# Two slots of a delta-rule loop round in one block with named waits, and no state product in the last chunk

## The chip, the cores and the metric

The kernel runs on one core of a Trainium2 chip. The metric is device time in microseconds (us), the median of several executions; it was 3731.39 us before the change. Five engines work side by side: TensorE (PE in the rows, its weight loads PEld), VectorE (DVE), ScalarE (ACT), GpSimd (POOL) and SyncE (SP), which here issues every DMA. They meet only through semaphores: an instruction adds to one when it is done, and another engine waits until it has reached a number.

## The reference

Two layers: a Mamba-like mixer and a ternary feed-forward, then a gated delta rule with 16 key heads and 32 value heads (two value heads per key head) and a second feed-forward. The change touches only the delta rule. For each of 2 sequences of 1024 tokens and each head, over chunks:

```python
attn = -(einsum('BHJLA,BHJMA->BHJLM', kbj, kj) * decay)     # strictly lower part
attn = fori_loop(1, chunk, correction_step, attn) + eye      # a triangular solve
v_corr = attn @ vbj ;  k_cd = attn @ (kbj * exp(gj))
def chunk_step(st, j):
    intra = where(upper1, 0, einsum('BHLA,BHMA->BHLM', qc, kc) * dm)
    v_new = vc - kcd @ st
    out_c = exp(gc) * (qc @ st) + intra @ v_new
    st = st * exp(gc_last) + (kc * exp(gc_last - gc)).T @ v_new
    return st, out_c
```

The queries, keys and values come from a projection, a causal convolution of four taps and a silu; the output is gated with silu(z), normalised by its root mean square and projected.

## The kernel before

The kernel takes chunks of 128 tokens, so a sequence has eight (`NC`). Its unit of work is a **slot** (`slot`), one call for one sequence `b` and one key head `h`. In a full slot four jobs of different heads run interleaved:

- **scan**: the eight chunks of head `h`, sequence `b`, one after the other. Chunk `c` multiplies the keys with the state (L1139), DVE makes `rest` (L1416), PE multiplies it with the solved triangle `TT` (L1159), ACT copies the result twice (`Und`, scaled, L1285, and `Un`, L1288), PE makes the addition to the state (L1175, the state product) and the output (L1165, L1178), DVE updates the state `S` (L1432) and the gated output `y` (L1440). `gate` (L1097) makes z for the next chunk.
- **follow**: prepares the other sequence `o` for the next slot. ACT takes silu of k, q, v (L1260) and squares; PE sums the squares of k and q (`norm`, L1110), the k sums into bank 0, the q sums into a spare bank "nq"; DVE makes scales from them (L1448 to L1457, L1463, L1386). `gram` (L1104) makes key products, and DVE weighs them into `E` in two halves (L1376; the second half in chunk 1). Then SP stores the diagonal blocks of `E` (L948), reads them back in another layout (L953), and POOL solves 32x32 triangles in 62 dependent steps (L1052, L1056). SP stores the result (L968) and reads it back twice (`TTc` L973, `TT` L976). In chunk 6 DVE transposes `TTc` (L1490), and PE grows the inverse to 64 and 128: x32 (L1219), y32 (L1229, L1231), x64 (L1245), t64 (L1253), which ends the slot.
- **conv**: the projections of the next head (`piece`, L1088, four matmuls per stage k, v0, v1, q) and their taps on DVE (L1367). It also loads the decay rows `G` and takes their exponential on ACT (L1350, chunk 7).
- **past** and the second half of scan's output: squares (L1263), root mean square on DVE (`rms`, L1391, L1393, then a first guess of the inverse root, L1386), refinement and scaling on POOL (L1009 to L1024), transposes and the output projection (L1117, L1128).

Each engine's order is written by hand as one loop over the chunks. Each slot is a stage of its own: a block with 50 semaphores that start at zero, and behind it a barrier of all engines that clears them (`stage`; the barrier is L66). The program runs two slots ahead, then a hardware loop of 15 rounds with two full slots each (b = 0, then b = 1), and three slots behind. In what follows slot A is the one with b = 0, right behind the loop's back edge, and slot B the one with b = 1, behind the barrier between two slots of a round.

Two places in the order matter below. In chunk 0 the four `piece` matmuls of the first stage stand behind the k sums and wait until DVE has read them from bank 0, because both use that bank. In chunk 4 DVE runs `rms` for the first half of y, behind ACT's square, before it comes to `rest` of chunk 5:

```python
if scan and c == 4:
    rms(first + 1, t.var[:, :])
    dve.wait_ge(var_ready, first + 1)
    guess(t.rstd[:, :], t.var[:, :]).then_inc(guessed, 1)
```

Of the kernel before, what the change touches and what calls it, by code (L numbers as in the profile page):

```python
# [21 lines left out]
I32 = mybir.dt.int32  # L22
ALU = mybir.AluOpType
# [3 lines left out]
P = 128  # L27
# [854 lines left out]
def slot(nc, k, banks, t, a, x, b, h, scan=False, follow=False, conv=False, past=False, load_wo=False, load_w=False):  # L882
# [3 lines left out]
    o = 1 - b  # L886
    hn = h if b == 0 else (h + 1 if h is not None else None)
    hc = h + 1 if h is not None else None

    names = []  # L890
    for c in range(NC):
        if scan:
            if c == 0:
                names.append("z0")
            if c < NC - 1:
                names.append(f"z{c + 1}")
        names += {0: ["nq"] if follow else [],
                  1: ["vt0", "vt1"] if follow else [],
                  2: (["vt2", "vt3"] if follow else []) + (["pyt0", "pyt1"] if past else []),
                  3: ["po0", "po1"] if past else [],  # L900
                  4: ["kt0", "kt1"] if follow else [],
                  6: (["yt0", "yt1"] if scan else []) + (["x32"] if follow else []),
                  7: (["y32"] if follow else []) + (["o0", "o1"] if scan else [])
                  + (["x64a", "x64b", "t64a", "t64b"] if follow else [])}.get(c, [])
    at = {n: i for i, n in enumerate(names)}
    spare = lambda n: banks[6 + at[n] % 2]
# [9 lines left out]
    with stage(nc, "spare_ready", "free6", "free7",  # L916
               "keys_seen", "rest_ready", "news", "decayed", "news_moved", "state_add", "state_ready", "outs", "gated",
               "z_moved", "silu_done", "squared", "norms", "norms_read", "scales", "grams", "E_ready", "PT_ready",
               "mine_ready", "taps_ready", "ngc_ready", "rows_in", "decay_in", "qe_ready", "masked", "G_ready",
               "product", "started", "chained", "tapped", "blocks_out", "blocks_in", "seed_in", "solve_step",  # L920
               "back_out", "back_in", "turned", "y_moved",
               "y_squared", "y_summed", "var_ready", "guessed", "roots", "newton", "y_normed", "wo_in", "w_in") as (
            block, spare_ready, free6, free7,
            keys_seen, rest_ready, news, decayed, news_moved, state_add, state_ready, outs, gated,
            z_moved, silu_done, squared, norms, norms_read, scales, grams, E_ready, PT_ready,
# [5 lines left out]
        given = lambda n: free[at[n] % 2]  # L931
        moved = lambda eng, n: eng.wait_ge(given(n), at[n] // 2 + 1)
        STEPS = 2 * (S32 - 1)
        first = 1 if past else 0
        first_guess = 1 if follow or past else 0

        @block.sync
        def _(sp):
            if follow:
                sp.dma_start(qe(o).rearrange("p c r l -> p c (r l)"),  # L940
                             a.rows[1, o, :, bass.ds(R * hn, R), :].rearrange("c r l -> c (r l)").partition_broadcast(P)
                             ).then_inc(decay_in, 16)
                sp.dma_start(t.inv[:, :], a.seed).then_inc(seed_in, 16)
                for q in range(NB32):
                    rows = slice(q * S32, (q + 1) * S32)
                    if q == 0:
                        sp.wait_ge(E_ready, NC)
                    sp.dma_start(a.blocks[q].rearrange("u j i -> j u i"),  # L948
                                 units(t.E[:, :, :, :])[rows, :, rows]).then_inc(blocks_out, 16)
# [767 lines left out]
```

## Time and profile before

| | |
|---|---|
| median of 3 executions | 3731.39 us (3729.07 to 3738.69) |
| the profiled execution's own time | 3726.74 us |
| its span, first to last instruction | 3724.7 us |
| PE, DVE, ACT, POOL busy | 2984.3, 1945.2, 1345.6, 1404.2 us |
| mean granted clock of TensorE | 0.887 of full speed |

The span is what the rows below are measured in; 2.0 us lie around it. Busy shares are averages over the whole program. The delta loop is the stretch from about 705 to 3494 us.

### The profile page before, as it was taken

To read this page: it belongs to the slowest core of one execution; us is meant where nothing else is said; L and a number is where in the kernel's file an instruction comes from. 1 tells how busy PE (TensorE), PEld (TensorE's weight loads), DVE (VectorE), ACT (ScalarE), POOL (GpSimd) and SP (SyncE) were. 2 spreads that over 40 slices of the span, in tenths; PEclk is the share of its full clock that TensorE was granted. 3 is DMA by queue.
4 is the path that set the end of the run, shared out by engine and by line. 5 is a ranking of instruction groups with operands and counts; after the bars stand their busy time and mean duration, and the time that the engine had idled before them with its cause. 6 is when DMAs were issued, how large, how long until landed. Compare 5 with 4: busy or idle time off the path is not lost. (4 is left out here: it accounts for less than half of the span.)

```text
span 3724.7 us, 52734 instructions
## 1 busy us (share of the span) xinstructions
PE 2984.3 (80%) x18654; PEld 2088.3 (56%) x18654; DVE 1945.2 (52%) x3978; ACT 1345.6 (36%) x2601; POOL 1404.2 (38%) x3211
## 2 busy tenths in 40 slices
PE   6778565688888888888888888888888888887687
PEld 3444442566666666666666666666666666666333
DVE  5454543455555555555555555555555555553323
ACT  4332322333333344434443333433433334433211
POOL 0110212444444444444444444544454444443100
PEclk8778776799999999999999999999999999998889
DMA  1110002222232232322332233222233222221000
GB/s 42 40 30 10 24 14 37 51 46 57 47 59 48 58 53 46 52 46 51 50 61 46 53 53 52 46 52 49 57 51 60 48 50 52 46 52 35 1 24 23
DMA packets 377392, 164.50 MB, mean 44 GB/s; under 512 B 278016, under 2 KB 360832, under 8 KB 376704
## 3 DMA queue, kind: packets, MB, share of 16 engines
q1 hardware_dynamic: 377216, 161.80, 23.4%
q8 instruction: 154, 2.52, 0.3%
q14 instruction: 22, 0.18, 0.0%
HBM read 134.75 MB, written 19.66 MB: 41 GB/s over the span
## 5 line engine op out<-in xcount | busy, mean ns | idle before, releaser
L1088 PE MATMUL psum<-x,d_w 128*128 128x512 f32 x1024 | 507.2, 626 | 112.9 <-DVE d_cv L1367 51.8
L1285 ACT ACTIVATE d_Und<-psum,d_sc 128x128 f32<-128x128 f32 x512 | 159.9, 363 | 799.8 <-PE psum L1159 799.5
L1052 POOL TENSOR_TENSOR d_prod<-d_inv,d_blk 128x126 f32<-128x126 f32 (+22 forms) x992 | 349.5, 352 | 119.0 <-DMA d_blk<-blocks 43.7
L1056 POOL TENSOR_TENSOR d_inv<-d_inv,d_prod 128x126 f32<-128x126 f32 (+22 forms) x992 | 364.2, 367 | 77.8
L1097 PE MATMUL psum<-d_wz,x 128*128 128x256 f32 x1024 | 306.9, 428 | 90.6 <-PEq L66 90.6
L1088 PEld LDWEIGHTS psum<-x,d_w 128*128 128x128 f32 x1024 | 187.8, 198 | 294.3 <-issue 164.8
L1432 DVE SCALAR_TENSOR_TENSOR d_S<-d_S,d_mine,psum 128x128 f32<-128x128 f32 x384 | 116.1, 344 | 397.1 <-PE psum L1175 397.1
L1159 PE MATMUL psum<-d_rest,d_TT 128*128 128x128 f32 x896 | 180.1, 331 | 175.3 <-DVE d_rest L1416 172.3
L997 POOL COPY d_taps<-d_taps_all 128x16 f32 (+1 forms) x32 | 6.3, 196 | 785.8 <-issue 394.2
L1159 PEld LDWEIGHTS psum<-d_rest,d_TT 128*128 128x128 f32 x896 | 139.3, 219 | 272.9 <-DVE d_rest L1416 258.4
L1274 ACT ACTIVATE d_z<-psum 128x256 f32<-128x256 f32 x256 | 97.8, 382 | 504.2 <-PE psum L1097 504.2
L1097 PEld LDWEIGHTS psum<-d_wz,x 128*128 128x128 f32 x1024 | 197.5, 214 | 113.4 <-issue 94.4
L1128 PE MATMUL psum<-d_yq,d_wo 128*128 128x512 f32 x520 | 249.4, 614 | 9.1 <-DVE d_TT L1497 8.3
L1367 DVE SCALAR_TENSOR_TENSOR d_cv<-psum,d_taps,d_cv 128x1023 f32<-128x1023 f32 (+2 forms) x192 | 244.9, 1276 | 20.3 <-ACT d_cv L1316 17.9
L1416 DVE SCALAR_TENSOR_TENSOR d_rest<-psum,d_mine,d_V 128x128 f32<-128x128 f32 x448 | 135.7, 344 | 156.7 <-PE psum L1139 156.7
L1175 PE MATMUL psum<-d_Und,d_K 128*128 128x256 f32 x512 | 199.7, 477 | 21.0 <-ACT d_Und L1285 20.9
L1009 POOL TENSOR_TENSOR d_spare<-d_roots 128x24 f32<-128x24 f32 x102 | 22.9, 225 | 497.9 <-DVE d_roots L1386 492.6
L1178 PEld LDWEIGHTS psum<-d_Un,d_PT 128*128 128x128 f32 x1024 | 182.9, 223 | 21.3
L1178 PE MATMUL psum<-d_Un,d_PT 128*128 128x128 f32 x1024 | 179.2, 304 | 0.0
L1440 DVE SCALAR_TENSOR_TENSOR d_y<-psum,d_iq,d_z 128x256 f32<-128x256 f32 x256 | 122.9, 480 | 95.6 <-PE psum L1175 84.1
L1165 PE MATMUL psum<-d_S,d_qe 128*128 128x128 f32 x896 | 162.2, 312 | 0.0
L1128 PEld LDWEIGHTS psum<-d_yq,d_wo 128*128 128x128 f32 x520 | 95.3, 193 | 118.8 <-issue 81.0
(290 smaller groups left out, 6182.7 us busy)
## 6 DMA issues: line engine op xcount, KB each, us to landing
d_G<-rows SPq DMA_DIRECT2D x32, 1024.0 KB, 13.8
d_qe<-rows SPq DMA_DIRECT2D x32, 1024.0 KB, 12.3
d_blk<-blocks SPq DMA_DIRECT2D x64, 256.0 KB, 3.8
d_w<-in_w_heads SPq DMA_DIRECT2D x17, 512.0 KB, 3.5
d_inv<-seed SPq DMA_DIRECT2D x32, 256.0 KB, 12.5
blocks<-d_E SPq DMA_DIRECT2D x128, 64.0 KB, 2.1
solved<-d_inv SPq DMA_DIRECT2D x64, 128.0 KB, 2.9
d_TTc<-solved SPq DMA_DIRECT2D x128, 64.0 KB, 2.3
```

What stands on the lines that cost most here:

```text
L1052: pool.tensor_tensor(prod, T[:, 0:m, j:j + 1].to_broadcast([P, m, w]), mid(A[:, j, j + 1:], m), ALU.mult).then_inc(solve_step, 1)
L1056: pool.tensor_tensor(T[:, 0:m, j + 1:], T[:, 0:m, j + 1:], prod, ALU.add).then_inc(solve_step, 1)
L1088: mm = pe.matmul(wide[:, j * W:(j + 1) * W], t.w[:, kt, w * P:(w + 1) * P], x[:, kt, b * L + j * W:b * L + (j + 1) * W], start=kt == 0, st ...
L1097: mm = pe.matmul(pair(out), x[:, kt, b * L + c * C:b * L + (c + 1) * C], t.wz[:, kt, :], start=kt == 0, stop=kt == KT - 1)
L1128: mm = pe.matmul(out[:, :], t.wo[:, r, i * P:(i + 1) * P], t.yT[:, r, :], start=r == 0, stop=r == R - 1)
L1159: mm = pe.matmul(banks[3][:, r * P:(r + 1) * P], TT(b)[:, c * R + r, :], rest[:, r * P:(r + 1) * P], start=True, stop=True)
L1165: pe.matmul(banks[4][:, r * P:(r + 1) * P], qe(b)[:, c, r, :], t.S[:, r, :], start=r == 0, stop=False)
L1175: pe.matmul(pair(banks[2]), K(b)[:, c, :], t.Und[:, p, :], start=True, stop=True).then_inc(state_add, 1)
L1178: mm = pe.matmul(banks[4][:, r * P:(r + 1) * P], PT(b)[:, c, r, :], t.Un[:, p, r * P:(r + 1) * P], start=c == 0 and r == 0, stop=r == R - 1)
L1285: ins = act.activation(t.Und[:, p, r * P:(r + 1) * P], banks[3][:, r * P:(r + 1) * P], ACT.Copy, scale=sc(b)[:, 2, c, r:r + 1])
L1367: dve.scalar_tensor_tensor(out=out[:, j:], in0=wide[:, 0:L - j], scalar=t.taps[:, s, TAPS - 1 - j:TAPS - j], in1=out[:, j:], op0=ALU.mult, ...
L1416: ins = dve.scalar_tensor_tensor(out=t.rest[:, r * P:(r + 1) * P], in0=banks[2][:, r * P:(r + 1) * P], scalar=t.mine[:, b, NUPTO, c, r:r + 1],
```

## The change

Instead of one stage per slot, the two slots of a loop round are put into one block; the two slots ahead of the loop share one, the three behind it share one. No barrier stands between them any more. Semaphores are not cleared between the slots of a block: each slot knows the counts that the slots before it leave (`z`), and adds them to its own. Where a slot reuses a buffer that the one before it still reads, a wait on the earlier slot's count is added (`since`). Four other edits come with it: the k sums go into a spare bank "nk" in place of bank 0; the first stage's `piece` matmuls in chunk 0 are spread (two right behind `gate(0)`, ahead of the scan's first product, one ahead of the k sums, one ahead of the q sums); `rms` of the first half moves on DVE from chunk 4 to chunk 5; and chunk 7 of the scan makes neither `Und` nor the state product, which nobody reads.

```diff
+    for b, h, on in todo:
+        plan.append(Step(plan[-1] if plan else None, b, h, **on))
+    def since(eng, sem, n):
+        if n > 0:
+            eng.wait_ge(sem, n)
...
             if follow:
+                since(sp, outs, z["outs"])
                 sp.dma_start(qe(o)...)
...
+            if follow:
+                since(pool, rest_ready, z["rest_ready"])
+                pool.tensor_copy(mine(o), ...)
             if conv:
+                since(pool, tapped, z["tapped"])
+                since(pool, G_ready, z["G_ready"])
...
             for c in range(NC):
+                if c == 0:
+                    since(pe, w_in, z["w_in"])
                 if scan and c == 0:
                     gate(0)
+                if conv and c == 0:
+                    piece(0, 0)
+                    piece(0, 1)
...
+                if scan and c == 0:
+                    since(pe, free6, (it.before.uses + 1) // 2 if before else 0)
+                    since(pe, free7, it.before.uses // 2 if before else 0)
                 rest = V(b)[:, 0, :] if c == 0 else t.rest[:, :]
...
-                if scan:
+                if scan and c < NC - 1:
                     pe.wait_ge(decayed, z["decayed"] + c + 1)
                     pe.matmul(pair(banks[2]), K(b)[:, c, :], t.Und[:, p, :], start=True, stop=True).then_inc(state_add, 1)
...
+                if conv and c == 0:
+                    piece(0, 2)
                 if follow and c == 0:
-                    norm(banks[0], ...).then_inc(norms, 1)
+                    out = take("nk")
+                    norm(out, ...).then_inc(spare_ready, 1)
                 if conv and c == 0:
-                    for i in range(4):
-                        piece(0, i)
+                    piece(0, 3)
...
                 if follow and c == 0:
+                    since(act, keys_seen, z["keys_seen"])
+                    since(act, tapped, z["tapped"] - 3)
                     silu(0, key(o), t.ck[:, :])
...
+                if scan and c < NC - 1:
                     for r in range(R):
                         ins = act.activation(t.Und[...], ...)
...
+                if c == 0:
+                    since(act, spare_ready, before.uses if before else 0)
...
-                if scan and c == 4:
+                if scan and c == 5:
                     rms(first + 1, t.var[:, :])
...
         with nc.Fori(0, HEADS - 1, hint_back_edge=True) as h:
-            step(0, h, scan=True, follow=True, conv=True, past=True, load_wo=True)
-            step(1, h, scan=True, follow=True, conv=True, past=True, load_w=True)
+            run((0, h, dict(load_wo=True, **all_on)), (1, h, dict(load_w=True, **all_on)))
```

## Rows read from the trace of the kernel before

**Rows 1.** One line, L1429: durations in ns, first and last start; one per scanning slot.
```profile
L1429 DVE COPY d_S<-psum x32: 423/424/426, 712.6 to 3448.2; 128x256 f32<-128x256 f32 x32
```

**Rows 2.** Waits of PE, 700 to 3400 us: total us, times, longest us.
```profile
PE psum L1159 <- DVE d_rest L1416: 159.3, 93, 4.2
PE psum L1097 <- PEq L66: 88.4, 31, 3.6
```

**Rows 3.** Timeline of PE, start of slot A: start, us, what [idle before].
```profile
1064.66 2.07 PE L1097 MATMUL psum<-d_wz,x 128*128 128x256 f32 x4 [3.48 <-PEq L66]
...
1072.27 3.70 PE L1088 MATMUL psum<-x,d_w 128*128 128x512 f32 x8 [0.26 <-DVE d_sums L1448]
```

**Rows 4.** Timeline of PE, start of slot B.
```profile
1151.54 1.10 PE L1097 MATMUL psum<-d_wz,x 128*128 128x256 f32 x4 [2.28 <-PEq L66]
...
1153.90 1.16 PE L1104 MATMUL psum<-d_key 128*128 128x128 f32 x8 [0.81 <-ACT d_key L1260]
...
1156.64 1.84 PE L1110 MATMUL psum<-ones,d_E 128*128 128x1 f32 x16
1158.74 5.40 PE L1088 MATMUL psum<-x,d_w 128*128 128x512 f32 x8 [0.26 <-DVE d_sums L1448]
```

**Rows 5.** Timeline of PE, slot B, chunks 5 to 7.
```profile
1204.55 1.22 PE L1159 MATMUL psum<-d_rest,d_TT 128*128 128x128 f32 x4 [4.08 <-DVE d_rest L1416]
...
1211.31 1.98 PE L1088 MATMUL psum<-x,d_w 128*128 128x512 f32 x4 [1.82 <-DVE d_cv L1367]
...
1225.86 1.22 PE L1175 MATMUL psum<-d_Und,d_K 128*128 128x256 f32 x2
```

**Rows 6.** Timeline of DVE, slot B, chunks 4 to 6.
```profile
1202.28 1.22 DVE L1391 TENSOR_REDUCE d_ss<-d_yq 128x8 f32<-128x1024 f32 x1 [3.64 <-ACT d_yq L1263]
...
1217.29 2.12 DVE L1490 STREAM_TRANSPOSE d_Tc<-d_TTc 32x512 f32<-32x512 f32 x3
```

**Rows 7.** Timeline of DVE, first slot behind the loop (no conv).
```profile
3370.18 2.16 DVE L1376 SCALAR_TENSOR_TENSOR d_E<-psum,d_sc,d_G 128x128 f32<-128x128 f32 x8
...
3416.96 2.13 DVE L1490 STREAM_TRANSPOSE d_Tc<-d_TTc 32x512 f32<-32x512 f32 x3 [6.53 <-DMA d_TT<-solved]
```

**Rows 8.** Timeline of SP: the last reads back, slot A, then slot B.
```profile
1123.47 2.08 SPq L976 DMA_DIRECT2D d_TT<-solved  x4
...
1210.51 2.08 SPq L976 DMA_DIRECT2D d_TT<-solved  x4
```

**Rows 9.** DMA issues: KB each, median us from issue to landing.
```profile
d_TT<-solved SPq DMA_DIRECT2D x128, 64.0 KB, 2.4
```

**Rows 10.** Timeline of DVE, slot A, chunks 1 and 6.
```profile
1079.12 2.16 DVE L1376 SCALAR_TENSOR_TENSOR d_E<-psum,d_sc,d_G 128x128 f32<-128x128 f32 x8 [0.28 <-PE psum L1104]
...
1129.51 2.12 DVE L1490 STREAM_TRANSPOSE d_Tc<-d_TTc 32x512 f32<-32x512 f32 x3
```

**Rows 11.** Timeline of ACT, start of slot B.
```profile
1151.49 1.28 ACT L1260 ACT_TABLE_LOAD   x1 [1.02 <-PEq L66]
1152.79 1.06 ACT L1260 ACTIVATE d_key<-d_ck 128x1024 f32<-128x1024 f32 x1
```

**Rows 12.** Timeline of DVE, slot B, chunks 0 and 1.
```profile
1158.52 0.17 DVE L1448 TENSOR_SCALAR d_sums<-psum 128x8 f32<-128x8 f32 x1 [1.94 <-PE psum L1110]
...
1165.85 0.17 DVE L1463 TENSOR_SCALAR d_sums<-psum 128x8 f32<-128x8 f32 x1 [3.02 <-PE psum L1110]
...
1167.28 2.16 DVE L1376 SCALAR_TENSOR_TENSOR d_E<-psum,d_sc,d_G 128x128 f32<-128x128 f32 x8 [0.28 <-PE psum L1104]
```

**Rows 13.** Opening of slot A: window, us, busy us by engine (x), clock, DMA, GB/s.
```profile
1064.70:1068.10 3.40, 3.40 (x14) 3.03 (x15) 0.00 (x0) 2.42 (x4) 0.33 (x3) 0.56 0.50 107
```

**Rows 14.** Timeline of POOL, slot B: y scaled, behind the solve.
```profile
1208.35 1.90 POOL L1024 TENSOR_TENSOR d_y<-d_y,d_rstd 128x1024 f32<-128x1024 f32 x1
```

**Rows 15.** Stretches of two solves: PE, PEld, DVE, ACT, POOL busy, clock, DMA.
```profile
649.70:676.80 27.10, 15.50 (x44) 7.47 (x42) 11.41 (x18) 4.32 (x5) 22.32 (x63) 0.84 0.24 39
1177.90:1205.00 27.10, 21.76 (x105) 14.79 (x104) 15.66 (x38) 8.21 (x16) 22.29 (x63) 0.99 0.22 36
```

More of the change, by code:

```diff
@@ L879, in _ @@
             sp.wait_ge(rows_stored, 64)
[L882 to L891, printed above, removed]
-        if scan:
[L893 to L906, printed above, removed]
+SEMAPHORES = (
+    "keys_seen", "rest_ready", "news", "decayed", "news_moved", "state_add", "state_ready", "outs", "gated",
+    "silu_done", "squared", "scales", "grams", "E_ready", "PT_ready",
+    "mine_ready", "taps_ready", "ngc_ready", "rows_in", "decay_in", "qe_ready", "masked", "G_ready",
+    "product", "started", "chained", "tapped", "blocks_out", "blocks_in", "seed_in", "solve_step",
+    "back_out", "back_in", "turned", "y_moved",
+    "y_squared", "y_summed", "var_ready", "guessed", "roots", "newton", "y_normed", "wo_in", "w_in")
@@ L1093, in gate @@
-            def gate(c):
-                out = take(f"z{c}")
-                for kt in range(KT):
-                    mm = pe.matmul(pair(out), x[:, kt, b * L + c * C:b * L + (c + 1) * C], t.wz[:, kt, :],
-                                   start=kt == 0, stop=kt == KT - 1)
-                mm.then_inc(spare_ready, 1)
-            def gram(half, rhs):
-                for c in range(4 * half, 4 * half + 4):
-                    mm = pe.matmul(cut(banks[5], c % 4), cut(key(o), c), cut(rhs, c), start=True, stop=True)
-                mm.then_inc(grams, 1)
@@ L1107, in norm @@
-            def norm(out, s):
-                for c in range(NC):
-                    mm = pe.matmul(out[:, c:c + 1], cut(s, c), k.ones[:, 0:1], start=True, stop=True)
-                return mm
-            def turn(name, parts):
-                out = take(name)
-                for i, m in enumerate(parts):
-                    mm = pe.transpose(cut(out, i), m, k.ident[:, :])
-                mm.then_inc(spare_ready, 1)
-            def turn_y(name, half, i):
-                turn(name, [t.y[:, half, 2 * i + c, r * P:(r + 1) * P] for r in range(R) for c in range(2)])
@@ L1371, in weigh @@
-            def weigh(half, f, out, ready):
-                dve.wait_ge(grams, (1 if f else 3) + half)
-                for c in range(4 * half, 4 * half + 4):
-                    for r in range(R):
-                        ins = dve.scalar_tensor_tensor(out=out[:, c, r, :], in0=cut(banks[5], c % 4),
-                                                       scalar=t.sc[:, o, f, c, r:r + 1], in1=t.G[:, c, r, :],
-                                                       op0=ALU.mult, op1=ALU.mult)
-                    if f:
-                        ins.then_inc(ready, 1)
-                if not f:
-                    ins.then_inc(ready, 1)
```

1093 lines of the change are left out of this document (598 added, 495 removed).

## The prediction

> **What bounds the kernel now.** I read the views from the coarse to the fine. A scanning slot takes 88.24 us on average: 31 slots lie between the first and the last start of one instruction that each slot has once, (3448.2 - 712.6) / 31 [rows 1]. So 32 slots are most of the time, and 15 rounds of two slots are where a change to the slot's order pays. Next I asked what PE waits for in them [rows 2]. The two largest groups are waits for `rest` from DVE, 159.3 us, and the barrier between slots, 88.4 us in 31 waits, 2.85 us each. The timelines show both. Behind the back edge PE stands 3.48 us, so slot A begins at 1064.66 - 3.48 = 1061.18 [rows 3]; between A and B it stands 2.28 us, so B begins at 1149.26 [rows 4] and A lasts 88.08 us. The largest wait for `rest` is 4.08 us, in chunk 5 [rows 5]: DVE stood 3.64 us for ACT's square, then reduced it, and only then came to `rest` [rows 6].
>
> A third thing must be read, though PE hardly waits for it now: the solve. From the second `weigh` of E a chain leads over DMA, POOL and DMA to the transposes of chunk 6. In the slot behind the loop, which has no taps, DVE waits for it 6.53 us: from 3370.18 + 2.16 = 3372.34 to 3416.96, a chain of 44.6 us [rows 7]. In a full slot DVE begins the transposes with no idle time before them. The last of four reads is issued some 0.5 us before the row's end and lands 2.4 us later [rows 8, 9], at 1127.45 in A and 1214.5 in B; the transposes begin at 1129.51 and 1217.29 [rows 10, 6]. So the solve has 2.1 us of slack in A and 2.8 us in B. Whatever the other edits gain ahead of chunk 6 beyond that slack counts only as far as the second `weigh` also comes earlier.
>
> **The opening of slot B.** With the barrier gone, PE goes on at 1149.26. It has the gate (1.10 us [rows 4]), two pieces (half of 3.70 us at full clock, 1.85 [rows 3]) and the first product with `TT` (0.6, half of the 1.22 at half clock in [rows 5]), until 1152.8. `gram` then waits for the first silu. ACT was free 1.02 us before its table load [rows 11]; the load is still needed, so silu ends at 1152.79 + 1.06 - 1.02 = 1152.83. `gram` starts at 1152.85 instead of 1153.90, 1.05 us earlier. From its start to the end of the k sums PE took 1156.64 + 1.84 - 1153.90 = 4.58 us; the third piece now stands in between, 0.93 us. The k sums end at 1158.36, and DVE reads them at 1158.4 instead of 1158.52 [rows 12]. So of the boundary's 2.28 us almost nothing is left at this point. The gain comes behind it: from reading the k sums to the second `weigh` DVE took 8.76 us, 3.02 and 0.28 of them waiting for the q sums and a `gram` that stood behind four pieces [rows 12]. With one piece left there, the q sums end at 1158.36 + 0.93 + 1.84 = 1161.1, before DVE comes to them (1158.4 + 4.31). That leaves 5.46 us of work: the second `weigh` starts at 1163.86 instead of 1167.28, **3.4 us earlier**.
>
> **The opening of slot A.** Here the barrier stays, and the pieces cost. The gate takes 2.07 us instead of 1.10, since PE has come from an idle stretch at a granted clock of 0.56, that is mostly 1.2 GHz, until 1068.1 [rows 3, 13]. Two pieces behind it take between 1.85 us (full clock) and 3.7 (half); 1.4 us at half and the rest at full make 2.55. `gram` then starts near 1069.6, the k sums end 4.58 + 0.93 later at 1075.1, and the second `weigh` starts 5.46 later at 1080.56, not at 1079.12 [rows 10]: **1.4 us later** (0.7 to 2.6 by the bounds).
>
> **`rms` behind chunk 5's taps.** `rest` no longer waits for the square: it can start when PE has multiplied the keys, 4.08 us before 1204.55. The product moves by some 3.4 us and, with no idle time before it, needs about 0.6 instead of 1.22 us [rows 5]. The taps then end about 4.1 us earlier, PE does its two pieces (1.98), and the next product starts 3.7 us earlier, since DVE now puts 1.6 us of `rms` between the taps and `rest` of chunk 6. What is late next is POOL: the guess of the inverse root comes some 8.3 us behind the keys' product, that is 4.8 us later than now against it; POOL stands until then with its solve done, and then needs, as it did from the solve's end at 1205.0 to 1210.25, some 5.3 us to refine and scale [rows 14, 15]. PE wants that y for its transposes just then. I cost this at nothing, since the transposes of the solve come later still; without that cover it is up to 1 us. Main path alone would then reach chunk 6 at -3.4 - 0.3 - 3.7 = -7.4 us in B and +1.4 - 0.3 - 3.7 = -2.6 us in A.
>
> **The solve takes over.** Its landing moves with the second `weigh`: B from 1214.5 to 1211.1, A from 1127.45 to 1128.9. Both are later than the main path, so they set the transposes: 6.2 us earlier in B, 0.6 us in A. Most of what `rms` frees goes into a wait of DVE for the read-back.
>
> **Chunk 7.** Without the state product PE saves 1.0 us where it runs at half clock as in [rows 5] (1.22 less the overlap; 0.45 at full clock), and the copy `Un` that the output needs comes sooner. I take 1.0 per slot.
>
> **The added waits.** SP's wait before the `qe` load needs the last output of the slot before, which PE makes some 10 us before a slot ends (1227 [rows 5] in a slot that ends near 1149.26 + 88.24), so in B the two loads go out some 12 us earlier than now; nothing is queued behind them but the stores of `E`. PE's wait before the first product needs DVE's last copy, which starts at the slot's end, and PE has 2.9 us of gate and pieces before it. POOL's copies stand behind ACT's exponentials (1.2 us behind the end), and POOL has nothing else until the guess. The k sums' new bank adds a turn between two banks that were free. All of these I take as nothing: the cover is named, and each would cost at most what is left of the 2.28 us.
>
> **The sum.** B -7.2, A -1.6, together -8.8 us. In this B the pieces fell into half clock (5.40 us instead of the 3.70 in A [rows 3, 4]), so 1.7 us of the 3.02 that DVE waited need not be there in every B; I take off 0.5 (between 0 and 1.7) and have -8.3 per round, -125 in 15 rounds. Outside the loop: one opening ahead of it (3 us), two boundaries behind it (4.6), `rms` in the last scanning slot, which has no solve (3.3), one state product (1.0): -12. The profiled execution, 3726.74 us with 2.0 of it outside its span, would take 3590; the median shown is 4.65 above that execution, so the forecast is 3731.39 - 137 = **3594 us**.
>
> **The rivals.**
> First, the solve does not take over, because its stores or reads come sooner than I think. For it: the chain was 44.6 us in one slot [rows 7], 45.1 and 46.2 in B and A. Against it: even 44.6 leaves A's landing behind its main path. Then the main path sets both slots, -7.4 - 2.6 - 2.0 + 0.5 = -11.5 per round: 3731 - 173 - 12 = 3546 us.
> Second, the change does not do what it says: the named waits bring the boundary back, one engine standing for another at B's opening. For it: ACT's exponentials, table load and silu stand in one line there in any case [rows 11]. Against it: nothing else ends later than 1.2 us behind the slot. B's chain then gains 1.1 instead of 3.4: -4.9 in B, -6.0 per round with A and the correction, 3634 us.
> Third, on the other side: POOL's solve, now on the path that sets the end, gets longer because DVE's work lies more densely beside it. It took 27.1 us with 11.41 us of DVE beside it and 27.1 with 15.66, at 22.32 and 22.29 us of POOL's own work [rows 15], which speaks against it. It decides from 4.15 us per slot, 15% of 27.1; at 30% it costs 8.1, net 4 in 30 slots, less the 12 outside: near 3840 us.
> The Trainium skill (GPSIMD Engine Reference, section Key points) has a rule that speaks for this third rival: GpSimd shares its SBUF interfaces with VectorE and contends with VectorE instructions that have two SBUF inputs or run in a 2-port mode. By that rule alone the denser slot would be the slower one; this trace does not agree so far, the two solves being equal with 4.25 us more of DVE beside one.
>
> **How the numbers follow.** A difference of 0.3%, 11 us, is about what a measurement of this kernel can tell from none. The likeliest case (0.54) is the sum, 3594 us, with 3575 to 3630 from its own bounds: A's opening 0.7 to 2.6 instead of 1.4, times 15, and chunk 7 at 0.45 instead of 1.0, times 31. The main-path case has 0.17 (3546), the returning boundary 0.18 (3634), the stretched solve 0.11, of which 0.04 lie within 0.3% and 0.07 beyond. That gives faster 0.89, same 0.04, slower 0.07. The range of 3540 to 3660 us takes in the first three cases with their bounds.
>
> **What would show it.** Right: no idle time of PE before B's gate, 3.48 us still before A's; no DVE wait for ACT's square in chunk 4; DVE's transposes waiting 1 to 2 us for the read-back in both slots, and PE with them; the second `weigh` starting 14.6 us behind B's start and 19.4 behind A's (18.0 and 17.9 now); the solve still 27.1 us; a round near 168 us. Wrong: transposes with no DMA wait (first rival), PE or ACT standing behind a `since` (second), solves over 28 us (third), or A's opening at half clock all the way.

## The result

| | us, median (range, runs) | ratio, 95% interval | clock of the profiled run |
|---|---|---|---|
| kernel before | 3730.23 (3727.91 to 3738.69, 4) | | 0.887 |
| changed kernel | 3687.22 (3669.59 to 3696.60, 4) | 0.9875 [0.9834, 0.9916] | 0.868 |

The change makes the kernel faster, by 43 us or 1.2%. Forecast were 137 us, and the measured time lies 27 us above the range. The granted clock fell too, from 0.887 to 0.868, which no step of the prediction had. Among the four runs of the changed kernel the faster ones have the higher clock: 3669.59 us at 0.873, 3684.18 at 0.869, 3690.26 at 0.868, 3696.60 at 0.863.

**Waits.** The largest waits of PE in the changed kernel's loop (690 to 3365 us; the columns of [rows 2]):

```profile
PE psum L1224 <- DVE d_rest L1509: 87.3, 158, 1.1
PE psum L1290 <- DVE d_Tc L1585: 64.5, 26, 4.0
PE psum L1145 <- DVE d_cv L1460: 55.7, 30, 1.9
PE psum L1154 <- PEq L66: 46.2, 16, 3.0
```

The barrier is gone in every second slot (88.4 to 46.2 us). The long waits for `rest` are gone too: none is over 1.1 us. In their place stands one that the kernel before does not have in its loop: x32 (L1290) waits for DVE's transposes, 64.5 us in 26 slots, 2.5 us each. That is the solve.

**The openings.** PE and DVE at the start of a slot B (it begins at 1139.30), then PE at the start of a slot A (it begins at 1224.81):

```profile
1139.23 1.13 PE L1154 MATMUL psum<-d_wz,x 128*128 128x256 f32 x4
1140.20 1.88 PE L1145 MATMUL psum<-x,d_w 128*128 128x512 f32 x4
...
1143.02 1.13 PE L1161 MATMUL psum<-d_key 128*128 128x128 f32 x8 [0.50 <-ACT d_key L1339]
...
1148.47 0.17 DVE L1542 TENSOR_SCALAR d_sums<-psum 128x8 f32<-128x8 f32 x1 [2.86 <-PE psum L1167]
...
1153.52 2.15 DVE L1469 SCALAR_TENSOR_TENSOR d_E<-psum,d_sc,d_G 128x128 f32<-128x128 f32 x8
...
1227.71 2.07 PE L1154 MATMUL psum<-d_wz,x 128*128 128x256 f32 x4 [2.91 <-PEq L66]
1229.58 3.62 PE L1145 MATMUL psum<-x,d_w 128*128 128x512 f32 x4
```

B's gate follows the last block product without a gap, and the second `weigh` (the last DVE row of B here) starts 14.2 us behind B's start; 14.6 were forecast, against 18.0 in [rows 12]. In A the gate and the first pieces run at the lower of the two levels, 1.2 GHz ("half clock" from here on): 2.07 and 3.62 us against 1.13 and 1.88 in B. The window over them says the same, clock 0.55:

```profile
1227.71:1234.00 6.29, 6.29 (x16) 3.87 (x17) 0.00 (x0) 2.13 (x3) 0.37 (x3) 0.55 0.56 120
```

**Chunks 5 to 6 of the same slot B**, DVE, where [rows 6] stood before:

```profile
1193.40 1.21 DVE L1484 TENSOR_REDUCE d_ss<-d_yq 128x8 f32<-128x1024 f32 x1
...
1202.08 2.13 DVE L1585 STREAM_TRANSPOSE d_Tc<-d_TTc 32x512 f32<-32x512 f32 x3 [2.08 <-DMA d_TT<-solved]
```

The reduce no longer waits for the square, and the transposes wait 2.08 us for the read-back. Both are as forecast. Up to the transposes a slot B is 4.5 us ahead of the kernel before (62.8 us behind the slot's start against 67.3, as medians over the loop's slots B).

**Behind x32.** From here the gain goes back. PE in the slot B of [rows 5], kernel before:

```profile
1219.70 2.37 PE L1219 MATMUL psum<-d_Tc,d_E 32*32 32x32 f32 x64 [0.92 <-ACT d_yq L1267]
...
1230.01 1.98 PE L1128 MATMUL psum<-d_yq,d_wo 128*128 128x512 f32 x4
```

PE in the same slot B as above, changed kernel (its first line is the product of chunk 5 that took 1.22 us in [rows 5]):

```profile
1195.68 0.68 PE L1224 MATMUL psum<-d_rest,d_TT 128*128 128x128 f32 x4 [0.16 <-DVE d_rest L1509]
...
1204.36 2.22 PE L1290 MATMUL psum<-d_Tc,d_E 32*32 32x32 f32 x64 [2.80 <-DVE d_Tc L1585]
1206.50 1.22 PE L1201 MATMUL psum<-d_S,d_key 128*128 128x256 f32 x2
...
1214.72 6.20 PE L1185 MATMUL psum<-d_yq,d_wo 128*128 128x512 f32 x8
...
1222.76 2.05 PE L1325 MATMUL psum<-d_TT,d_blk 64*64 64x64 f32 x32
```

The window from x32's start to the slot's end, first in the kernel before, then in the changed kernel (us, busy us by engine, clock, DMA share, GB/s):

```profile
1219.70:1238.20 18.50, 17.50 (x248) 13.39 (x248) 8.77 (x12) 8.74 (x22) 0.00 (x0) 0.82 0.02 8
```

```profile
1204.36:1224.81 20.45, 19.65 (x246) 14.71 (x246) 8.87 (x12) 7.71 (x19) 0.67 (x1) 0.67 0.01 2
```

The stretch has two matmul records fewer (the state product), and lasts 1.95 us longer, at 0.67 instead of 0.82.

The 15 rounds of the loop show where the forecast was lost. Means of their slots in us, from each trace; the last column is the kernel with the filled wait of the next section:

| | before | changed | filled wait |
|---|---|---|---|
| B, start to x32 | 70.3 | 65.2 | 66.4 |
| B, x32 to end | 17.9 | 20.0 | 15.6 |
| A, start to x32 | 70.9 | 70.7 | 69.3 |
| A, x32 to end | 17.5 | 19.3 | 17.0 |
| round | 176.6 | 175.2 | 168.2 |

Ahead of x32 a round gains 5.4 us, where the prediction's terms give 6.3. Behind x32 it loses 4.0, where the prediction has a gain of 2.0. That is most of what is missing.

Over the whole trace the o projection is the clearest gauge, first in the kernel before, then in the changed one (busy us, mean ns):

```profile
L1128 PE MATMUL psum<-d_yq,d_wo 128*128 128x512 f32 x520 | 249.4, 614 | 9.1 <-DVE d_TT L1497 8.3 <-ACT d_yq L1267 0.8
```

```profile
L1185 PE MATMUL psum<-d_yq,d_wo 128*128 128x512 f32 x520 | 300.1, 729 | 2.5 <-DVE d_TT L1592 1.6 <-ACT d_yq L1346 0.8
```

Two slots B of one and the same trace of the changed kernel show what the clock goes with:

```profile
785.66:873.33 87.67, 78.16 (x529) 57.63 (x528) 49.37 (x111) 34.53 (x72) 41.24 (x96) 0.86 0.26 46
1316.76:1397.19 80.43, 70.17 (x529) 50.84 (x528) 49.18 (x111) 34.52 (x72) 41.24 (x96) 0.98 0.23 47
```

The same 529 matmul records, DVE, ACT and POOL equally busy, and 7.2 us between them, at 0.86 and 0.98.

### The profile page after: what moved, and what is told of

Same layout as the page of the kernel before. It is cut to its first block and busy times, and to the rows that moved or that the text cites. A ratio compares the mean times of both kernels' runs of the same rounds, so it can differ in the third digit from the quotient of the medians.

```text
span 3688.5 us, 52289 instructions
## 1 busy us (share of the span) xinstructions
PE 3026.2 (82%) x18582; PEld 2094.3 (57%) x18590; DVE 1940.5 (53%) x3978; ACT 1323.1 (36%) x2537; POOL 1411.8 (38%) x3211
## 5 line engine op out<-in xcount | busy, mean ns | idle before, releaser
L1145 PE MATMUL psum<-x,d_w 128*128 128x512 f32 x1024 | 548.1, 658 | 117.2 <-DVE d_cv L1460 74.6
L1365 ACT ACTIVATE d_Und<-psum,d_sc 128x128 f32<-128x128 f32 x448 | 140.9, 368 | 756.1 <-PE psum L1224 755.7
L1145 PEld LDWEIGHTS psum<-x,d_w 128*128 128x128 f32 x1024 | 196.7, 207 | 277.9 <-issue 142.9
L1154 PE MATMUL psum<-d_wz,x 128*128 128x256 f32 x1024 | 280.3, 398 | 46.2 <-PEq L66 46.2
L1185 PE MATMUL psum<-d_yq,d_wo 128*128 128x512 f32 x520 | 300.1, 729 | 2.5 <-DVE d_TT L1592 1.6
L1460 DVE SCALAR_TENSOR_TENSOR d_cv<-psum,d_taps,d_cv 128x1023 f32<-128x1023 f32 (+2 forms) x192 | 244.9, 1276 | 20.6 <-ACT d_cv L1401 18.2
L1154 PEld LDWEIGHTS psum<-d_wz,x 128*128 128x128 f32 x1024 | 182.0, 198 | 64.3 <-issue 48.3
L1185 PEld LDWEIGHTS psum<-d_yq,d_wo 128*128 128x128 f32 x520 | 119.0, 237 | 139.2 <-issue 115.1
L1247 PEld LDWEIGHTS psum<-d_Un,d_PT 128*128 128x128 f32 x1024 | 165.9, 208 | 12.2 <-ACT d_Un L1369 0.2
L1241 PE MATMUL psum<-d_Und,d_K 128*128 128x256 f32 x448 | 147.6, 412 | 29.5 <-ACT d_Und L1365 29.5
L1201 PE MATMUL psum<-d_S,d_key 128*128 128x256 f32 x448 | 158.2, 439 | 0.0
```

Source lines behind the costliest of these rows:

```text
L1145: mm = pe.matmul(wide[:, j * W:(j + 1) * W], t.w[:, kt, w * P:(w + 1) * P], x[:, kt, b * L + j * W:b * L + (j + 1) * W], start=kt == 0, st ...
L1154: mm = pe.matmul(pair(out), x[:, kt, b * L + c * C:b * L + (c + 1) * C], t.wz[:, kt, :], start=kt == 0, stop=kt == KT - 1)
L1185: mm = pe.matmul(out[:, :], t.wo[:, r, i * P:(i + 1) * P], t.yT[:, r, :], start=r == 0, stop=r == R - 1)
L1201: pe.matmul(pair(banks[2]), cut(key(b), c), flat(t.S[:, :, :]), start=True, stop=True).then_inc(keys_seen, 1)
L1241: pe.matmul(pair(banks[2]), K(b)[:, c, :], t.Und[:, p, :], start=True, stop=True).then_inc(state_add, 1)
L1247: mm = pe.matmul(banks[4][:, r * P:(r + 1) * P], PT(b)[:, c, r, :], t.Un[:, p, r * P:(r + 1) * P], start=c == 0 and r == 0, stop=r == R - 1)
```

## The experiments

Each was compared with runs of the kernel before on the same chip; "the changed kernel" is 3687 us. Filling means these lines on PE, ahead of a wait; their result is not read:

```diff
                         out = take("x32")
+                        for i in range(2):
+                            pe.matmul(banks[5][:, :], k.ident[:, :], x[:, 0, b * L:b * L + W], start=True, stop=True)
                         pe.wait_ge(turned, z["turned"] + 1)
```

| run | us | ratio to before, 95% interval | clock |
|---|---|---|---|
| filled_wait | 3582.6 | 0.9587 [0.9571, 0.9603] | 0.915 |
| scan_before_x32 | 3616.4 | 0.9684 [0.9665, 0.9702] | 0.883 |
| scan_before_x32_filled | 3615.4 | 0.9690 [0.9669, 0.9710] | 0.893 |
| scan_before_x32_product_kept | 3662.3 | 0.9811 [0.9790, 0.9833] | 0.868 |
| before_rms_in_chunk_5 | 3729.5 | 0.9982 [0.9957, 1.0008] | 0.885 |
| before_rms_in_chunk_5_filled | 3672.9 | 0.9835 [0.9809, 0.9860] | 0.907 |
| rms_back_in_chunk_4 | 3718.3 | 0.9958 [0.9942, 0.9975] | 0.863 |
| before_without_last_state_product | 3784.5 | 1.0125 [1.0099, 1.0151] | 0.859 |
| last_state_product_kept | 3682.5 | 0.9859 [0.9835, 0.9884] | 0.874 |
| filled_wait_product_kept | 3606.7 | 0.9653 [0.9624, 0.9682] | 0.922 |
| boundary_alone | 3718.6 | 0.9950 [0.9929, 0.9971] | 0.876 |
| late_pieces_in_A | 3655.3 | 0.9785 [0.9764, 0.9806] | 0.874 |
| filled_wait_late_pieces | 3572.5 | 0.9555 [0.9536, 0.9574] | 0.908 |
| scan_before_x32_late_pieces | 3620.1 | 0.9687 [0.9670, 0.9704] | 0.876 |
| o0_in_the_wait | 3569.8 | 0.9561 [0.9540, 0.9583] | 0.915 |
| o0_in_the_wait_late_pieces | 3565.4 | 0.9548 [0.9527, 0.9570] | 0.912 |
| o0_and_one_at_round_end | 3591.7 | 0.9608 [0.9591, 0.9625] | 0.902 |
| o0_and_two_at_round_end | 3587.3 | 0.9593 [0.9564, 0.9622] | 0.907 |

### Is it the clock behind the wait for the solve?

**filled_wait**, the edit above in the changed kernel.

> The changed kernel with two matmuls of 128x512 whose result nobody reads (each 0.93 us at full clock by the pieces' rows), put on PE ahead of its wait for the turned solve in every slot. They add PE work and take no wait away. Theory 1 (the granted clock falls because PE stands): the work from x32 to the slot's last block product runs at full clock again, o projection 614 instead of 729 ns a matmul; 2 to 3 us per slot back, 3600 to 3630 us. Theory 2 (the clock has nothing to do with the wait): no gain, and up to 1.85 us per slot lost where the wait is shorter than the filling, 3687 to 3740 us.

It gave 3582.6 us, better than Theory 1's range: 105 us under the changed kernel although every slot has 1.98 us more of PE's work. PE, then DVE, in a slot B of it (it begins at 1121.12), and the window from x32 to the slot's end:

```profile
1185.23 1.98 PE L1287 MATMUL psum<-x,ident 128*128 128x512 f32 x4 [0.79 <-ACT d_yq L1348]
1187.15 2.11 PE L1292 MATMUL psum<-d_Tc,d_E 32*32 32x32 f32 x64
...
1194.52 1.98 PE L1185 MATMUL psum<-d_yq,d_wo 128*128 128x512 f32 x4
...
1200.66 2.04 PE L1327 MATMUL psum<-d_TT,d_blk 64*64 64x64 f32 x32
```

```profile
1184.59 2.13 DVE L1587 STREAM_TRANSPOSE d_Tc<-d_TTc 32x512 f32<-32x512 f32 x3 [1.68 <-DMA d_TT<-solved]
```

```profile
1187.15:1202.70 15.55, 14.44 (x247) 10.96 (x246) 8.78 (x12) 7.69 (x19) 0.77 (x1) 1.00 0.01 2
```

x32 starts 66.0 us behind the slot's start, 1 us later than in the slot B above (65.1), and the slot ends 81.6 us behind it instead of 85.5. The stretch behind x32 takes 15.55 instead of 20.45 us, at 1.00 instead of 0.67. DVE still waits for the read-back; only PE no longer stands. The same trace holds the opposite case. In four of the loop's 30 slots, all of them A, the filling was too short and PE still stood 0.5 to 1.0 us ahead of x32; there the stretch behind x32 takes 18.9 to 20.6 us at 0.67 to 0.73, in the other 26 slots 15.6 to 16.6 at 0.90 to 1.00. One of the four:

```profile
1273.44 2.16 PE L1292 MATMUL psum<-d_Tc,d_E 32*32 32x32 f32 x64 [1.00 <-DVE d_Tc L1587]
```

```profile
1273.44:1293.93 20.49, 19.70 (x247) 14.73 (x247) 8.87 (x12) 7.70 (x19) 0.25 (x1) 0.67 0.42 52
```

That shows the cause: the wait for the solve costs little, the half clock behind it costs the gain. The length of a wait doesn't tell the fall by itself: in the changed kernel's trace five slots with waits of 0.9 to 2.0 us ahead of x32 kept 0.90, and three with 0.9 to 1.0 fell to 0.73 or 0.74.

**scan_before_x32**: real work in the wait. Three moves, nothing added (PE's x32 goes from chunk 6 behind chunk 7's products with `TT` and `qe`, DVE's transposes behind chunk 7's `rest`, ACT's copy X32 behind chunk 7's `Un`):

```diff
-                    if follow and c == 6:
-                        out = take("x32")
...
+                    if follow and c == 7:
+                        out = take("x32")
...
+                    if follow and c == 7:
+                        dve.wait_ge(back_in, z["back_in"] + 16 * 2 * NB32)
```

> The changed kernel with real work in the wait instead of filling: PE does chunk 7's products with keys, `TT` and `qe` ahead of x32, DVE does chunk 7's `rest` ahead of the three transposes, ACT copies `Un` of chunk 7 ahead of X32. No work is added or left out. Theory 1 (the clock falls where PE stands for the solve): PE's wait of 2.5 us shrinks to under 1 us, the o projection goes back to some 630 ns a matmul, 3560 to 3610 us. Theory 2 (what counts is the chain from the solve to the slot's last block product, the clock is a side matter): the chain starts up to 1 us later behind `rest`, gains nothing, 3687 to 3715 us.

3616.4 us is just above Theory 1's range, but not for its reason: the o projection stayed at 748 ns. The gain is a shorter path, since chunk 7's products no longer stand between x32 and the slot's end: in slots B that stretch takes 16.9 instead of 20.0 us as means, at clock 0.70 and 0.69, and a slot B 82.5 instead of 85.2. The clock fell all the same. Two runs looked for it:

> The kernel with chunk 7's scan products ahead of x32 (3616 us; its o projection still ran at half clock, 748 ns a matmul), with the two filling matmuls ahead of the wait for the turned solve as well. Theory 1 (clock): o projection, x32 and y32 at full clock, some 3 us per slot back and up to 1.9 us of filling paid where the wait is short: 3540 to 3590 us. Theory 2 (filling only adds PE work): 3616 to 3675 us.

> The same kernel (3616 us) with chunk 7's state product put back instead of the filling; it stands behind x32 there. Theory 1: if the clock has already fallen ahead of x32, as its granted clock shows (half from 1193.3 us, x32 from about 1192), the product comes too late to hold it up: 3616 to 3650 us. If the product holds it up from there too: 3570 us.

Filling gained nothing (3615.4), and with the state product back it took 3662.3 us, 46 us more and beyond either forecast. In the filled trace the fall comes later than the filling. x32 follows it, PE then waits for ACT's copy of X32, and half clock begins in that wait, at 1196.1 us. PE, then a window behind that point, where the clock is 0.50:

```profile
1190.84 1.88 PE L1235 MATMUL psum<-x,ident 128*128 128x512 f32 x4
1192.65 2.11 PE L1240 MATMUL psum<-d_Tc,d_E 32*32 32x32 f32 x64
...
1196.13 0.23 PE L1302 MATMUL psum<-d_prod,d_TTc 32*32 32x32 f32 x1 [0.73 <-ACT d_prod L1427]
...
1199.49 5.38 PE L1185 MATMUL psum<-d_yq,d_wo 128*128 128x512 f32 x8
```

```profile
1196.20:1202.90 6.70, 6.70 (x100) 4.74 (x101) 3.22 (x4) 3.53 (x9) 0.00 (x0) 0.50 0.01 2
```

By these rows the filling was lost because PE stood again behind it, ahead of the long matmuls; no run fills that second wait too. Why the product cost 46 us in that order I did not find out; in its trace A's second `weigh` starts 20.9 us behind the slot's start as a median, 19.0 without the product, so part of it lies in A's opening.

### What is moving `rms` worth?

**before_rms_in_chunk_5**, one line of the kernel before, and then the same with the filling; **rms_back_in_chunk_4** is the reverse line in the changed kernel:

```diff
-                if scan and c == 4:
+                if scan and c == 5:
                     rms(first + 1, t.var[:, :])
```

> The kernel before with one edit of the change alone: `rms` behind chunk 5's taps. Fixed durations: the main path gains 3.7 us up to the solve's slack of 2.1 us in A and 2.8 us in B, -4.9 us per round and 3.3 us in the last scanning slot, 3655 us. Theory 1 (the wait for the solve that then stands ahead of x32 costs clock): most of that is given back, 3700 to 3735 us, with the half clock moved from chunk 5 to behind x32.

> The kernel before with `rms` behind chunk 5's taps (3730 us alone, no gain that can be measured) and the two filling matmuls ahead of the wait for the turned solve. If the term of the prediction was right and only the clock behind the wait ate it: -4.9 us per round and 3.3 us outside, 3655 us, up to 31 us more where the filling is longer than the wait (1 us a slot). If `rms` gains nothing for another reason: 3730 us or, with the filling's time, 3790 us.

> The changed kernel (3687 us) with the sum of squares `rms` put back behind chunk 4's taps. Theory 1 (what PE waits for is only moved: the wait for ACT's square went, a wait for the solve came, and each lowers the granted clock for the work behind it): the wait for the solve shrinks from 2.5 us to near nothing, the half clock goes back from behind x32 into chunk 5, and the time stays within 15 us of 3687. Theory 2 (the prediction's steps with fixed durations): the main path gets 3.7 us later, beyond the 2.5 us that it now waits, so about 1.2 us per slot and 3725 us. Theory 3 (named waits and A's opening eat the gain, `rms` is worth its 3.7 us): 3687 + 31 x 3.7 = 3800 us.

By itself the move gains nothing that can be measured (3729.5 us, in ten runs from 3696.9 at clock 0.885 to 3747.2 at 0.869). PE's long waits for `rest` are gone, x32's wait for the solve is 62.4 us instead of 20.9 over the whole trace. With the filling it is 3672.9 us, inside the forecast of 3655 to 3686. What the filling alone would give the kernel before was not tried, so how much of the 62 us is the move's stays open. Put back in the changed kernel it costs 31 us; Theory 2 with 3725 us was nearest (3718.3), and Theory 1, which allowed 15 us, missed. The half clock did come back ahead of x32 (a clock of 0.81 in the 18 us ahead of it as a mean of the loop's slots, 0.96 in A and 0.99 in B in the changed kernel), but it did not leave the stretch behind x32: x32 waits for ACT alone, 0.93 us, and the stretch still takes 18.8 us at 0.76. So the wait for the solve is not the only way to lose the clock there.

### What is the last state product worth?

**before_without_last_state_product** leaves chunk 7's `Und` and state product out of the kernel before; **last_state_product_kept** puts them back into the changed kernel, **filled_wait_product_kept** into the filled one:

```diff
-                if scan:
+                if scan and c < NC - 1:
                     pe.wait_ge(decayed, c + 1)
                     pe.matmul(pair(banks[2]), K(b)[:, c, :], t.Und[:, p, :], start=True, stop=True).then_inc(state_add, 1)
```

> The kernel before with chunk 7's decayed copy and unused state product left out, nothing else. The prediction's term: 1.0 us in each of 31 slots, 31 us under the kernel before. At full clock only 0.45 us each: 14 us. If ACT's copies or the y product set chunk 7's end instead: nothing.

> The changed kernel with chunk 7's decayed copy and unused state product put back: everything else of the change stays. Theory 1 (PE's unused product kept the granted clock up for y32 and the o projection; without it these run at half clock): 3687 - 48 = 3640 us, the 48 us being what leaving it out cost the kernel before; o projection near 614 ns a matmul instead of 729. Theory 2 (the prediction's term, the product costs 0.45 to 1.0 us a slot): 3701 to 3718 us.

> The kernel with two filling matmuls ahead of the wait for the turned solve (3583 us), and chunk 7's state product put back on top. If the product acts through the clock alone, and the filling holds that up already, only the product's own time is left: +0.45 to +1.0 us per slot, 3597 to 3614 us. If it acts in another way (the order of ACT's copies, the y product), it gains here too: under 3575 us.

This is the plainest miss. Less work made the kernel before 48 us slower. The o projection in it:

```profile
L1128 PE MATMUL psum<-d_yq,d_wo 128*128 128x512 f32 x520 | 305.2, 740 | 2.5 <-DVE d_TT L1501 1.7 <-ACT d_yq L1268 0.8
```

740 ns instead of 614: with the product, PE was back at full clock when it came to the o projection, without it it was not. In this trace's loop the loss lies in slots A, 92.2 us as a mean instead of 88.4; slots B stay at 88.2. Why one product decides this, no run shows. In the changed kernel, where the clock is down there anyway, keeping the product makes no difference that can be told (3682.5), and the o projection stays at 715 ns; Theory 1's 3640 us was wrong. With the clock held it costs 24 us, 0.75 us in each of the 32 scanning slots, inside the 0.45 to 1.0 of the prediction. The term was right for a held clock alone.

### What is the boundary worth, and what does A's opening cost?

**boundary_alone** has `rms` back in chunk 4 and the product kept; **late_pieces_in_A** puts A's first piece group back behind the k sums, here in the changed kernel, and in two others:

```diff
-                    if conv and c == 0:
+                    if conv and c == 0 and before:
                         piece(0, 0)
                         piece(0, 1)
...
-                        piece(0, 3)
+                        for i in ((3,) if before else range(4)):
+                            piece(0, i)
```

> The changed kernel with `rms` back behind chunk 4's taps and chunk 7's state product put back: what is left is the shared block with its named waits, the k sums' bank and the pieces in front. The prediction's terms: -3.4 us in B and +1.4 us in A per round and 7.6 us outside, 3731 - 38 = 3693 us. By the runs so far, if leaving the product out costs 48 us here as in the kernel before: 3718 - 48 = 3670 us; if it is worth nothing here as in the changed kernel: 3715 us.

> The changed kernel with slot A's first piece group back behind the k sums; slot B keeps two pieces in front. Theory 1 (clock behind the wait for the solve): A's second `weigh` comes some 2 us earlier, so PE's wait for the solve in A falls by about as much, and with it some of the half clock; -2 to -4 us in 15 rounds, 3630 to 3657 us. Theory 2 (A's opening was only mis-sized by 0.6 us and sets nothing else): -0.6 to -1.4 us per round, 3666 to 3678 us. Theory 3 (the opening has no part, A's main path sets the end): 3687 us as before the edit.

> The changed kernel with both edits: the two filling matmuls ahead of PE's wait for the turned solve (3583 us alone), and slot A's first piece group behind the k sums (3655 us alone, 32 us under the changed kernel). If the two losses are separate (A's opening, and the clock behind the wait), they add: 3583 - 32 = 3551 us. If the late pieces helped in part only through the clock behind x32, which the filling holds up already, the gain is what A's second `weigh` still comes earlier with the filling in place, 18.25 against 17.80 us: 0.45 us in 15 rounds, 3576 us.

> The kernel of the run before it with slot A's first piece group behind the k sums as well. If the two losses are separate: 32 us under that kernel. If A's opening mattered through the clock behind x32 alone: within 7 us of it.

The boundary alone gained 16 us, not 38. Its second `weigh` comes at 14.2 us in B and 19.2 in A (forecast 14.6 and 19.4), so the openings were sized well; but a slot B is 86.6 us and a slot A 90.6, where the kernel before has 88.2 and 88.4, and the o projection takes 676 ns. Its x32 waits only 0.92 us, for ACT, and the product is kept, yet the stretch behind x32 takes 18.4 us in A and 19.3 in B where the kernel before has 17.5 and 17.9; what lets the clock fall there I did not find out. Late pieces in A gained 32 us in the changed kernel, as Theory 1 had it, but 10 us with the filling and nothing (3620.1 against 3616.4) in the other order. So no fixed price per round fits A's opening.

**The round's end.** On the kernel of the next part, one and then two of the filling matmuls behind slot B's last block product, where PE stands 2.9 us:

```diff
+                    if scan and follow and c == 7 and it is plan[-1]:
+                        for i in range(1):
+                            pe.matmul(banks[5][:, :], k.ident[:, :], x[:, 0, b * L:b * L + W], start=True, stop=True)
```

> The kernel with the first half of the o projection in the wait (3570 us), and one matmul of 128x512 whose result nobody reads behind slot B's last block product, where PE stands for the other engines and the back edge (2.9 us in each round). Theory 1 (A's gate and pieces run at half clock because PE stands there): standing shortened by 1 us; if that is enough to hold the clock, A's gate takes 1.0 instead of 2.07 us and its first pieces 1.9 instead of 3.4, 2.5 us per round, 3533 us; if not, 3570 us. Theory 2 (the gate is slow behind a back edge for another reason): 3570 us.

> The same with two such matmuls: standing shortened by 2 us, at most 0.8 us of them later than the other engines' ends. Theory 1: 3533 to 3545 us. Theory 2: 3570 to 3582 us.

Neither gained: 3591.7 and 3587.3 us, against 3569.8. As ratios to the kernel before on the same chip, the first loses (0.9608 to 0.9561), and the second can't be told from no change (0.9593 [0.9564, 0.9622] to 0.9561 [0.9540, 0.9583]). PE at the end of a round with two:

```profile
1033.12 1.98 PE L1331 MATMUL psum<-x,ident 128*128 128x512 f32 x4
1036.86 1.12 PE L1154 MATMUL psum<-d_wz,x 128*128 128x256 f32 x4 [1.75 <-PEq L66]
1037.82 1.88 PE L1145 MATMUL psum<-x,d_w 128*128 128x512 f32 x4
```

With two, A's gate runs at full clock behind all 14 back edges of the loop (1.12 instead of 2.07 us), so what PE did ahead of the back edge decides its clock; but it starts later behind the last block product, 3.7 us here and in half of the rounds, 5.0 to 5.5 in the others, against 2.4 to 3.0 without them. I had taken that time for standing only. With one, the gate still took 2.07 us in nine of the 14. In this way there was nothing to gain at this place.

### A version better than both

**o0_in_the_wait**: half of the o projection stands ahead of x32 (its tile taken before x32's, so that the banks' order holds), DVE adds it behind chunk 7's `rest`:

```diff
+                    if scan and c == 6:
+                        moved(pe, "yt0")
+                        moved(pe, "yt1")
+                        since(pe, wo_in, z["wo_in"] + (16 if load_wo else 0))
+                        project("o0", 0)
                     if follow and c == 6:
                         out = take("x32")
...
+                    if scan and c == 7:
+                        add("o0", 0, b * L)
```

> The changed kernel with real work in the wait: the first half of the o projection (four records of 128x512 in a slot, 1.85 us at full clock) stands ahead of x32 instead of behind y32, its sum is added by DVE behind chunk 7's `rest`. No work is added or left out. Theory 1: it holds the clock as the filling did (3583 us), and the 2.1 us that half of the projection took behind y32 are gone from the path as well: 3583 - 31 x 2.1 = 3518 us at best, 3570 us where DVE's copies of y32 or its earlier sum stand in the way. Theory 2 (work in the wait does not hold the clock, the filling acted otherwise): the path is only 2.1 us shorter, 3687 - 65 = 3622 us.

> The kernel of the run before it with slot A's first piece group behind the k sums as well: 10 us less, as with the filling (3583 to 3573 us), if A's second `weigh` is again only some 0.5 us earlier; 32 us less, as in the changed kernel (3687 to 3655 us), if more of A's opening runs at half clock again.

3569.8 us, and 3565.4 with late pieces, 4.5% under the kernel before and 122 us under the changed one, with the same work. The clock is 0.915, as with the filling. Of the 2.1 us a slot that leave the path only some 0.4 arrive (3582.6 - 3569.8 over 32 slots, hardly more than the intervals allow to tell): with half of the projection gone behind y32, PE waits there for DVE, for `acc` 21.1 us and for `TT` 11.3 us in all, ahead of x64.

## Why the prediction was wrong

**What failed** is one assumption below the whole sum: the durations behind a moved wait were kept, those behind x32 above all. The prediction said that most of what `rms` frees goes into a wait for the read-back, and then let x32 to the last block product take as long as before, less 1.0 us for the product. But PE stands in that wait, and the work behind it ran at half clock: 20.45 instead of 18.50 us for fewer instructions in the slot shown, 4.0 us more per round as means, where 2.0 less were forecast. Filling the wait gains 105 us; the forecast missed by 93. With the clock held the change lands at 3583 us, 11 us from the forecast of 3594, and a round takes 168.2 us where 168 were forecast. That this is so close is in part luck: behind x32 the filled kernel is 2.8 us per round below the kernel before, which had lost some clock there too, and ahead of x32 it gains 5.6 us, not 6.3. So not all of the 105 us is gain that the change had lost.

Step by step:

- **Opening of B**: right. 14.4 us as a median of the loop's slots B (14.2 to 15.7) against 14.6.
- **Opening of A**: 19.9 us as a mean against 19.4, inside its bounds of 18.7 to 20.6; but seven of the loop's 15 slots A stand at 20.9 to 21.0, above the bounds, and the others at 18.2 to 19.4. "A's opening at half clock all the way" had been named as a way to be wrong, and it is so in the slot shown; undoing it was worth 32 us or 10 or nothing, depending on what else was changed.
- **`rms`**: the wait it was to remove is gone. It moved; the clock's fall moved with it, from chunk 5 (1.22 us a product before, 0.68 now) to behind x32, and nothing was gained by that alone.
- **The solve takes over**: right. DVE's transposes wait for the read-back; in B they start 62.8 us behind the start instead of the 61.8 that follow from 6.2 us less than [rows 6], the chain from the second `weigh` to the landing being 48.1 instead of 47.1 us (medians of the loop's slots B).
- **Chunk 7**: the term of -1.0 us per slot had no fixed sign: -0.75 with the clock held, nothing that can be told in the changed kernel, +1.5 in the kernel before (48 us over 32 slots). The 1.0 us had been read from a product at half clock.
- **The added waits**: right. At B's opening POOL's two copies wait for ACT's exponential until 1140.64, 1.3 us behind B's start, and POOL has nothing else until 1153.15, as foreseen; no other engine stands behind one of these waits.

**The rivals.** The first (main path alone sets both slots) fell: DVE waits for the read-back. The second (the boundary comes back) lay on the right side of the forecast, though 53 us short, which was luck: its mechanism did not occur. No engine on the path stands behind a named wait at B's opening, and the boundary lost its gain behind x32. The third (the solve stretched) fell too: the loop's 30 solves take 27.15 to 27.22 us each, against 27.06 to 27.12 in the kernel before. One of them, as [rows 15]:

```profile
1164.13:1191.30 27.17, 24.59 (x122) 17.19 (x121) 16.12 (x39) 9.03 (x20) 22.37 (x62) 1.00 0.18 36
```

27.2 us, with 22.37 of POOL and 16.12 of DVE. The Trainium skill (GPSIMD Engine Reference, section Key points) names contention with VectorE instructions that have two SBUF inputs or run in a 2-port mode. In this window every DVE instruction reads at least one of its tensors from PSUM, so the case of two SBUF inputs did not arise, and the prediction was wrong to set the rule against these solves; the full slot of [rows 15] has no such instruction either.

A rival was missing: that a wait moved to another place of PE's order costs by what stands behind it. [rows 5] held the hint, a product at 1.22 us right behind a wait of 4.08, twice its length at full clock, and I used it as a gain where the wait goes without asking where the wait comes. The Trainium skill (TensorE: Matmul & The Clock Gate, section Part 1: The HAM clock gate) says that the lower level is the default and that activity releases it; the pair 0.67 and 1.00 behind a standing and a filled wait agrees.

**What stays open**: how much of the filled kernel's gain each edit brings, since the terms don't add (the boundary alone 16 us, `rms` alone 7, within its error; the product alone -48; all three 43), and how much the filling would give the kernel before; why the clock falls behind x32 where no wait for the solve stands there (boundary_alone, rms_back_in_chunk_4); and what would hold the clock in the order with scan products ahead of x32.

## What to carry to other kernels

When an edit moves a wait of PE, cost the work behind its new place at both clock levels, and look for the long stretches of PE work on the path there; here that was eight records of o projection per slot, 592 ns or up to 1222 each. Independent PE work that the slot owes anyway belongs into such a wait, and two matmuls that nobody reads are a quick test of whether the clock is the cause. PE work that looks useless may be what keeps the clock up: time its removal alone.

## What was not expected of the hardware

Leaving a matmul of 0.45 to 1.0 us (and the copy that fed it) out of each slot made the kernel before 1.25% slower, and adding 1.98 us of unread matmuls per slot made the changed kernel 2.8% faster (3582.6 to 3687.2). The kernel before with `rms` moved also varied more from run to run: it spread over 50 us in ten runs, its time falling as the granted clock rose, where 13 runs of the kernel before beside it spread over 14 us.
